# Two attention stages and a dense stage of a graph network: a product widened to 128 rows, a table loaded ahead, work moved between engines

### Which function is being tuned?

```python
h = relu(layernorm(x) @ W_in + b_in)
for l in range(2):
    q, k, v = h @ Wq + bq, h @ Wk + bk, h @ Wv + bv      # 4 heads of 32
    e = edge_weight @ We                                  # (12500, 1) @ (1, 128)
    alpha = sum(q[tgt] * (k[src] + e), head) / sqrt(32)
    a = softmax of alpha over the edges of one target
    out = segment_sum((v[src] + e) * a, tgt)
    x_r = h @ Wskip + bskip
    beta = sigmoid(concat([out, x_r, out - x_r]) @ Wbeta)
    h = h + relu(batchnorm(beta * x_r + (1 - beta) * out))
x = x + h                                                 # then the message network
```

### What does the change do?

It does five things. The edge weight's product with `We` uses 128 rows: `We` is zero but for its first row, and the edge weight's row is loaded into all 128 partitions. The first attention stage makes 13 early values instead of 10. Both attention stages run a one-element exponential ahead of the wait for the shifted scores, and a one-element sigmoid right behind the exponential. The first stage's ScalarE takes three values ahead of the exponential instead of four. In the second dense stage the look-ups read their index straight from the loaded table, in four batches of 25, with one copy of 25 row numbers a batch in place of 100 copies in and 100 out; and the two sums of each edge chunk move from VectorE to GpSimd.

```diff
@@ -376,7 +376,9 @@
                 pool.memset(w.power[:], -0.5).then_inc(ones_made, 1)
                 pool.memset(w.eps[:], EPS).then_inc(ones_made, 1)
                 pool.memset(w.two[:], 2.0).then_inc(ones_made, 1)
-                pool.wait_ge(ones_made, 7)
+                pool.memset(w.We[:], 0.0).then_inc(ones_made, 1)
+                pool.memset(w.spare[:], 0.0).then_inc(ones_made, 1)
+                pool.wait_ge(ones_made, 9)
                 pool.affine_select(out=w.ident[:], in_=w.ident[:], compare_op=ALU.not_equal, fill=1.0, base=0,
                                    pattern=[[-1, 128]], channel_multiplier=1).then_inc(ones_made, 1)
 
...
@@ -583,7 +585,8 @@
                     act.dma_start(w.We_col[:], a["L0_gnn_We"].rearrange("l o f -> f (l o)")).then_inc(later_loaded, 16)
                     act.dma_start(w.b1a[:], a["L1_gnn_b1a"].rearrange("(h f) -> f h", h=2)).then_inc(later_loaded, 16)
                     act.dma_start(w.b1b[:], a["L1_gnn_b1b"].rearrange("(f o) -> f o", o=1)).then_inc(later_loaded, 16)
-                act.dma_start(w.We[:], a["L0_gnn_We"].rearrange("l o f -> o l f")).then_inc(later_loaded, 16)
+                act.wait_ge(ones_made, 8)
+                act.dma_start(w.We[0:1], a["L0_gnn_We"].rearrange("l o f -> o l f")).then_inc(later_loaded, 16)
                 act.dma_start(w.b2b[:], a["L1_gnn_b2b"].rearrange("(o f) -> o f", o=1).to_broadcast([TILE, D])).then_inc(later_loaded, 16)
 
                 def make_xn(k):
...
@@ -689,9 +692,10 @@
         rows_stored, rows_stored2 = (ph.stored(n, 3) for n in ("rows_stored", "rows_stored2"))
         y_stored = ph.stored("y_stored", 4)
         src, src_loaded, src_row = ready.src, ready.src_loaded, w.src_row.rearrange("p c j -> p (c j)")
-        si, entry = ph.sb("si", [TILE, U, 1], I32), ph.sb("entry", [TILE, U, MAPW], I32)
-        looked_up = ph.loaded("looked_up", U)
-        m = Group(**{n: ph.stage(n + "_made") for n in "si row bn h2 turned rows xz sig y ystats".split()})
+        BATCH = 25
+        entry = ph.sb("entry", [TILE, 2, BATCH, MAPW], I32)
+        looked_up = ph.loaded("looked_up", 2)
+        m = Group(**{n: ph.stage(n + "_made") for n in "row bn h2 turned rows xz sig y ystats".split()})
         eyw, econt, eyb = (ph.sb(n, [128, 2, CH]) for n in ("eyw", "econt", "eyb"))
         eact = ph.sb("eact", [128, CH])
         hd, yd = edge.hd, edge.hs
...
@@ -789,26 +793,34 @@
 
                 last_node = pool.to_reg(NODES - 1)
 
+                pool.wait_ge(src_loaded, 16)
+
                 def look_up(k, q, r):
-                    pool.wait_ge(m.si, made(k))
-                    pool.wait_ge(m.row, made(k - U))
-                    pool.sem_inc(ph.seen, 1)
-                    pool.indirect_dma_start(entry[:, q], None, scratch.node_map, bass.IndirectOffsetOnAxis(si[:, q], 0),
-                                            bounds_check=last_node, oob_is_err=False).then_inc(looked_up[q], 16)
-
-                unrolled(NCHUNK, U, [(0, look_up)])
+                    batch, i = k // BATCH, k % BATCH
+                    if i == 0:
+                        pool.wait_ge(m.row, made(batch - 2))
+                        pool.sem_inc(ph.seen, 1)
+                    pool.indirect_dma_start(entry[:, batch % 2, i], None, scratch.node_map, bass.IndirectOffsetOnAxis(src[:, k:k + 1], 0),
+                                            bounds_check=last_node, oob_is_err=False).then_inc(looked_up[batch % 2], 16)
+
+                def edges_h(c, s, r):
+                    pool.wait_ge(e.bnw, made(c))
+                    pool.tensor_tensor(eyw[:, s], eyw[:, s], hd[:, at(c)], ALU.add).then_inc(e.hw, 1)
+                    pool.wait_ge(e.bn, made(c))
+                    pool.wait_ge(e.hw, made(c))
+                    pool.tensor_tensor(hd[:, at(c)], eact[:], hd[:, at(c)], ALU.add).then_inc(e.hn, 1)
+
+                unrolled(NCHUNK, U, [(0, look_up), (4, edges(edges_h))])
 
             @block.vector
             def _(dve):
                 batch_norm_scale(dve, w, 0, b)
 
-                def take_index(k, q, r):
-                    dve.wait_ge(m.row, made(k - U))
-                    dve.tensor_copy(si[:, q], src[:, k:k + 1]).then_inc(m.si, 1)
-
-                def take_row(k, q, r):
-                    dve.wait_ge(looked_up[q], 16 * r + 16)
-                    dve.tensor_copy(src_row[:, k:k + 1], entry[:, q, 0:1]).then_inc(m.row, 1)
+                def take_rows(k, q, r):
+                    batch = k // BATCH
+                    if k % BATCH == BATCH - 1:
+                        dve.wait_ge(looked_up[batch % 2], 16 * BATCH * (batch // 2 + 1))
+                        dve.tensor_copy(src_row[:, k - BATCH + 1:k + 1], entry[:, batch % 2, :, 0]).then_inc(m.row, 1)
 
                 def make_h2(k, q, r):
                     dve.wait_ge(m.bn, made(k))
...
@@ -832,13 +844,6 @@
                     dve.wait_ge(e.bn, made(c - 2))
                     dve.tensor_tensor_scan(eyb[:, s, ::-1], econt[:, s, ::-1], yd[:, at(c), ::-1], eyb[:, 1 - s, 0:1],
                                            ALU.mult, ALU.subtract).then_inc(e.yb, 1)
-
-                def edges_h(c, s, r):
-                    dve.wait_ge(e.bnw, made(c))
-                    dve.tensor_tensor(eyw[:, s], eyw[:, s], hd[:, at(c)], ALU.add).then_inc(e.hw, 1)
-                    dve.wait_ge(e.bn, made(c))
-                    dve.wait_ge(e.hw, made(c))
-                    dve.tensor_tensor(hd[:, at(c)], eact[:], hd[:, at(c)], ALU.add).then_inc(e.hn, 1)
 
                 def edges_y(c, s, r):
                     dve.wait_ge(e.sig, made(c))
...
@@ -851,9 +856,8 @@
 
                 dve.memset(eyb[:, 1, 0:1], 0.0).then_inc(e.init, 1)
                 dve.wait_ge(e.init, made(0))
-                dve.wait_ge(src_loaded, 16)
-                unrolled(NCHUNK, U, [(0, take_index), (3, take_row), (1, make_h2), (4, make_y), (5, ystats),
-                                          (2, edges(spread)), (4, edges(edges_h)), (7, edges(edges_y))])
+                unrolled(NCHUNK, U, [(7, take_rows), (1, make_h2), (4, make_y), (5, ystats),
+                                          (2, edges(spread)), (7, edges(edges_y))])
 
             @block.tensor
             def _(pe):
...
@@ -1198,10 +1202,10 @@
 
 
     U, C = 4, ECHUNK
-    EARLY = C if l else 10
+    EARLY = C if l else 13
     with phase(nc, f"att{l}") as ph:
         hd, hs = edge.hd, edge.hs
-        ew = ph.sb("ew", [1, U, CH])
+        ew = ph.sb("ew", [128, U, CH])
         qs, prod = ph.sb("qs", [128, 2, CH]), ph.sb("prod", [128, 2, CH])
         sel = ph.sb("sel", [128, C, 128])
         ind = ph.sb("ind", [128, 32])
...
@@ -1261,7 +1265,7 @@
                 def load_weight(k):
                     q = k % U
                     hold(sp, ph.seen, m.v, made(k - U))
-                    sp.dma_start(ew[:, q], weight_row(a, k)).then_inc(ew_loaded[q], 16)
+                    sp.dma_start(ew[:, q], weight_row(a, k).to_broadcast([128, CH])).then_inc(ew_loaded[q], 16)
 
                 def load_cont(k):
                     q = k % U
...
@@ -1431,12 +1435,15 @@
                     steps(C, [(0, source), (1, query), (1, value)])
                 else:
                     steps(C, [(0, query)])
-                    for k in range(4):
+                act.activation(w.spare[:, 1:2], w.spare[:, 0:1], ACT.Exp)
+                if l == 0:
+                    for k in range(3):
                         value(k)
                 act.wait_ge(shifted, 1)
                 act.activation(ex[:], run[:], ACT.Exp).then_inc(exps_made, 1)
+                act.activation(w.spare[:, 2:3], w.spare[:, 0:1], ACT.Sigmoid)
                 if l == 0:
-                    for k in range(4, EARLY):
+                    for k in range(3, EARLY):
                         value(k)
                 steps(C, [(0, late_value), (1, gate)])
 
...
@@ -1855,7 +1862,7 @@
         L = LAYERS
         w = Group(
             W_in=sb("W_in", [128, D]), Wq=sb("Wq", [128, L, D]), Wk=sb("Wk", [128, L, D]), Wv=sb("Wv", [128, L, D]),
-            Wskip=sb("Wskip", [128, L, D]), We=sb("We", [1, L, D]), We_col=sb("We_col", [128, L]), gate_h=sb("gate_h", [128, L, D]),
+            Wskip=sb("Wskip", [128, L, D]), We=sb("We", [128, L, D]), spare=sb("spare", [128, 4]), We_col=sb("We_col", [128, L]), gate_h=sb("gate_h", [128, L, D]),
             gate_out=sb("gate_out", [128, L, D]), heads=sb("heads", [128, D + 32]), blocks=sb("blocks", [128, D]), ident=sb("ident", [128, 128]), minus=sb("minus", [128, 128]),
             W1a=sb("W1a", [128, 2, 256]), W1b=sb("W1b", [128, 2, D]), W2a=sb("W2a", [128, 2, 256]),
             W2b=sb("W2b", [128, 2, D]), b_in=sb("b_in", [128, 1]), bq=sb("bq", [128, L]), bk=sb("bk", [128, L]),
```

More of the change, by code:

```diff
@@ L435, in make_gates @@
                     dve.wait_ge(loaded, LOADED)
-                    dve.wait_ge(ones_made, 8)
+                    dve.wait_ge(ones_made, 10)
                     for l in range(LAYERS):
@@ L531, in _ @@
```

(2 more changed lines are left out.)

### What does the profiler show before the change?

One profiled execution on the slowest core, in us unless ns is written; L12 is line 12 of the kernel. 1 busy time (PEld: TensorE's weight loads), 2 busy tenths in 40 slices (PEclk: granted clock), 3 DMA queues, 4 the chain that ended last, 5 costly groups with the idle time before them and its releaser, 6 DMA issues. The chain is left out here.

```text
span 2186.2 us, 31042 instructions
## 1 busy us (share of the span) xinstructions
PE 1943.1 (89%) x7584; PEld 1105.4 (51%) x7584; DVE 1611.9 (74%) x3468; ACT 1311.2 (60%) x2509; POOL 1218.4 (56%) x944
## 2 busy tenths in 40 slices
PE   3899999989999698889588789699999999699997
PEld 2444444444333344444333334477777777355554
DVE  6799999967699899999434489777777775455553
ACT  3688888862212577777333311588888885566662
POOL 7466665508870333333488423655555555788874
PEclk9899999999899899999789889799999999799999
DMA  6888888845221799999644225799999994644431
GB/s 176 257 259 259 260 258 254 253 146 113 54 56 40 240 369 369 360 365 367 218 122 122 76 90 192 276 360 346 341 348 341 343 315 131 179 127 124 125 99 25
DMA packets 283372, 478.33 MB, mean 219 GB/s; under 512 B 78551, under 2 KB 155236, under 8 KB 283070
## 3 DMA queue, kind: packets, MB, share of 16 engines
q1 hardware_dynamic: 232971, 443.20, 60.5%
q0 software_dynamic: 46400, 33.03, 7.2%
q10 hardware_dynamic: 3824, 0.13, 0.1%
HBM read 274.28 MB, written 202.55 MB: 218 GB/s over the span
## 5 line engine op out<-in xcount | busy, mean ns | idle before, releaser
L401 POOL DMA_INDIRECT first_x<-in_x,first_index x200 | 262.9, 1314 | 156.9 <-ACT first_xn L595 85.2
L796 POOL DMA_INDIRECT second_entry<-node_map,second_si x100 | 129.2, 1292 | 198.5 <-DVE src_row L811 168.8
L1030 POOL TENSOR_TENSOR last_xh<-hd 125x512 f32<-125x512 f32 x100 | 127.9, 1280 | 179.2 <-DVE last_x L1058 179.0
L1123 PE MATMUL last_psO<-W2b,last_hid 128*125 128x128 f32 x1600 | 190.9, 273 | 0.0
L1114 PE MATMUL last_psH<-last_g,W2a 128*128 128x500 f32 x400 | 185.6, 586 | 1.3 <-DVE last_hid L1076 1.3
L1123 PEld LDWEIGHTS last_psO<-W2b,last_hid 128*125 128x125 f32 x1600 | 182.4, 188 | 0.9 <-issue 0.9
L213 ACT ACTIVATE last_xn<-last_x,last_nb,last_rstd 125x128 f32<-125x128 f32 x400 | 164.0, 487 | 0.7 <-DVE last_nb L1070 0.7
L1165 POOL DMA_INDIRECT out<-elast_o,elast_ends x100 | 128.0, 1280 | 49.0 <-issue 44.0
L555 PE MATMUL first_psW<-first_h,W_in 128*128 128x500 f32 x300 | 153.5, 594 | 0.0
L1165 POOL DMA_INDIRECT node_map<-att_er,att_idx x100 | 130.0, 1300 | 33.9 <-issue 29.9
L1157 POOL DMA_INDIRECT att_rows<-h_rows,src_row x100 | 130.9, 1309 | 30.5 <-issue 29.9
(11 more groups left out here) (288 smaller groups left out, 5077.6 us busy)
## 6 DMA issues: line engine op xcount, KB each, us to landing
hd<-h_rows SPq DMA_DIRECT2D x50, 512.0 KB, 5.8
first_x<-in_x SPq DMA_DIRECT2D x99, 256.0 KB, 2.8
hd<-in_x SPq DMA_DIRECT2D x49, 512.0 KB, 7.0
hT<-first_h SPq DMA_DIRECT2D x100, 250.0 KB, 3.1
yT<-first_y SPq DMA_DIRECT2D x100, 250.0 KB, 2.3
yT<-second_y SPq DMA_DIRECT2D x50, 500.0 KB, 7.3
hd<-yT SPq DMA_DIRECT2D x50, 500.0 KB
h_rows<-second_rows SPq DMA_DIRECT2D x50, 448.0 KB, 7.5
```

Source lines behind the costliest of these rows:

```text
L401: pool.indirect_dma_start(x[:, to % X, j], None, a["x"], bass.IndirectOffsetOnAxis(index[:, end, r % 2, j:j + 1], 0), bounds_check=last_no ...
L796: pool.indirect_dma_start(entry[:, q], None, scratch.node_map, bass.IndirectOffsetOnAxis(si[:, q], 0), bounds_check=last_node, oob_is_err= ...
L1030: pool.tensor_tensor(xh[:, q % 4], xin(q), hin(q), ALU.add).then_inc(m.xh, 1)
L1123: last = pe.matmul(psO[q % 2][0:TILE, j * D:(j + 1) * D], tile_cols(hid[:, q % 4, h], j, False), w.W2b[:, h], start=(h == 0), stop=(h == 1))
```

### What were the times without the change?

| | before |
|---|---|
| median of 3 runs | 2191.03 us (2189.14 to 2195.44) |
| profiled execution, its own time | 2187.99 us |
| its span | 2186.2 us |
| TensorE (PE) busy | 1943.1 us, 89% |
| VectorE (DVE) busy | 1611.9 us, 74% |
| ScalarE (ACT) busy | 1311.2 us, 60% |
| GpSimd (POOL) busy | 1218.4 us, 56% |
| DMA, whole span | 478.33 MB, mean 219 GB/s |

### Did it help?

Faster: a run takes 0.88% less time than it did.

| | before | after |
|---|---|---|
| median | 2191.57 us (5 runs, 2189.14 to 2197.37) | 2174.16 us (5 runs, 2170.03 to 2177.06) |
| ratio, 95% interval | | 0.9912 (0.9895 to 0.9930) |
| span of the profiled execution | 2186.2 us | 2172.4 us |
| VectorE busy / GpSimd busy | 1611.9 / 1218.4 us | 1569.7 / 1302.8 us |

What follows compares the result with a forecast made beforehand. The prediction took TensorE at half clock to bound the first attention stage, DMA the second dense stage, gathers the other attention stage. Terms of 6, 2 and 2 us (10 us) plus 3 us led to 2178 us, range 2162 to 2186.

Steps and rivals of the forecast that it cites:

- the leading mechanism: First attention stage: products of 128 rows keep TensorE's granted clock at 1.00, where four records with two one-row ones had 0.50.
- Thirteen values in 21 us, spreading 6 us earlier: First attention stage: 13 x 4 x 0.41 = 21 us, ending near 576; spreading starts about 6 us earlier.
- The forecast's reading of the slow records: First attention stage's early values: a TensorE record at clock 0.50 takes 0.83 us (5.00/6).
- The exponential's table, 2.8 us: First attention stage: table loaded ahead takes some 2.8 us out of VectorE's 3.55 us wait; weights ready near 574.
- First spread products at full clock, 2 us: First attention stage: the first spread products run at full instead of half clock, worth some 2 us.
- Three chunks more out of the late loop, 2 us gained: First attention stage: three chunks leave the late loop, saving VectorE an operation of about 0.7 us in each: 2 us.
- Nothing in the second attention stage: Second attention stage: held by its gathers, so no gain expected there.
- The second dense stage, 3 us: Second dense stage: DMA engines full at 1.01; taking copies and adds from VectorE gives 3 us, mostly in the stage's ends.
- The forecast's other case: Second dense stage: if VectorE rather than the DMA sets the pace, 15 us more go; no chance of its own.
- The forecast's case for a loss: GpSimd's 50 adds, 64 us, hold up TensorE's edge products; half stays on the path, giving 2210 us; slower 0.06.

### Why was the prediction right, and which of its steps were not?

**The main cause.** The gain comes mostly from the 128 rows, which kept TensorE's clock up in the softmax stretch of the first attention stage. The kernel before alternated products of 128 rows with products of one row; TensorE was busy 5.00 of 5 us, and some 13 us after the first value product the granted clock fell to 0.50 (1.2 GHz). With 128 rows it stayed at 1.00 (2.4 GHz). The 128 rows and their wider loads added to the kernel before, and nothing else, took it from 2191.32 to 2178.06 us: 13.3 us by the medians, 10.5 us by the ratio (0.9952, 0.9938 to 0.9965), of the 17.4 us of the whole change. One row put back into the changed kernel took it from 2174.16 to 2199.86 us. Everything but the rows of that product was the same in the second pair, so it is shown and not argued that these rows cost the time. That they do it mostly by the clock is read from the traces. Here are four products of the kernel before, two ahead of the fall of the clock and two behind it:

```profile
557.69 1.10 PE L1342 MATMUL att_bank<-att_ew,We 1*128 1x500 f32 x2
558.72 1.10 PE L1341 MATMUL att_bank<-hs,Wv 128*128 128x500 f32 x2
...
572.53 2.03 PE L1342 MATMUL att_bank<-att_ew,We 1*128 1x500 f32 x2
574.49 2.04 PE L1341 MATMUL att_bank<-hs,Wv 128*128 128x500 f32 x2
```

From start to start a product of two records took 1.03 us ahead of the fall and 1.96 us behind it, where two products of 128 rows in turn take 0.84 us each. So the mix was slower at the full clock too, for a reason that no run shows. But at 1.03 us throughout, the twenty products would have ended some 20.7 us behind the first one, before the weights were ready (22.17 us behind it); it is the fall of the clock that held spreading until 27.65 us. The Trainium skill's page "TensorE: Matmul & The Clock Gate" (Part 1) has two levels of this clock, set by how busy the engine has recently been. The traces agree on the two levels. On "busy" the measurement decides: an engine that the profile shows busy without a gap ran at half clock, so the profile's busy share is not a sign that the clock is granted.

**The total.** Forecast were 2178 us (2162 to 2186) and 13 us of gain; measured were 2174.16 us and 17.4 us, or 13.8 us between the two traces. The direction, the range and the leading mechanism hold. That the sum came so near is in part luck, as its terms were off in both directions. By the traces the first attention stage gave 9.2 us from its first value product to the batch norm, where 10 were forecast; the second dense stage gave 5.0 for 3 and the second attention stage 4.2 for nothing, while the run lost 4.3 us ahead of the first value product, for which the forecast had no term.

- *Thirteen values in 21 us, spreading 6 us earlier.* The clock held, at 1.68 us a value, 21.8 us for thirteen. But TensorE waited another 1.70 us at the sixth value. ScalarE, in its fixed order, made the exponential and loaded the sigmoid's table (1.28 us) before it took the fourth value and freed its buffer. Spreading began 23.73 us behind the first value product instead of 27.65: 3.9 us, not 6. The forecast's reading of the slow records was also off: it divided 5.00 us by the 6 records that touch the window, 0.83 us, and from start to start they took 0.98 us. Its sum did not use that figure.
- *The exponential's table, 2.8 us.* VectorE's wait fell from 3.55 to 0.69 us, so the size is right, but its make-up is not. These two lines of ScalarE stand ahead of the exponential in the kernel before:

```profile
562.96 0.68 ACT L1415 ACTIVATE hs<-att_bank,bv 128x500 f32<-128x500 f32 x1 [1.39 <-PE att_bank L1342]
563.65 1.28 ACT L1437 ACT_TABLE_LOAD   x1
```

  The scores were ready at 562.05 us. ScalarE first waited 0.91 us for the fourth value, took it in 0.68 us, and then loaded the table in 1.28 us. With the 128 rows alone the fourth value came sooner, and VectorE's wait was already 2.20 us:

```profile
564.80 1.20 DVE L1552 TENSOR_TENSOR_SCAN att_fwd<-att_cont,att_ex 128x500 f32<-128x500 f32 x1 [2.20 <-ACT att_ex L1439]
```

  So 1.35 of the 2.86 us are the rows', and 1.51 the table's and the order's. The Trainium skill's page "ScalarE: Activation LUTs" (What ACT_TABLE_LOAD costs) gives some 1283 ns for the load, as the trace has it. In the changed kernel none of this shortens the stage directly, since the weights are ready 4.5 us before the values end.
- *First spread products at full clock, 2 us.* This held: their four records took 1.84 us instead of 3.70.
- *Three chunks more out of the late loop, 2 us gained.* The loop did become 2.5 us shorter. But with ten early values, and all else as in the changed kernel, the stage took 155.39 us from its first value product to the batch norm; with thirteen, 157.25. Spreading began 4.4 us later with thirteen, because the values and no longer the weights were the last to be ready. The forecast had about 2 us of this delay, values at 576 us against weights at 574, which would just have paid for the loop's gain; the longer values and the wait of 1.70 us made it more.
- *Nothing in the second attention stage.* It became 4.2 us shorter between its start and its weights in the two traces, but 1.7 us of that lie in the gathers and are no more than the scatter of the profiles (158.9 to 162.0 us). Behind the last gather every profile with 128 rows took 31.7 to 31.9 us, every one with one row 32.5 to 34.3 us, so 0.6 to 2.6 us are the rows'. This stage makes all of its values between the gathers, with the same product. In the ten microseconds before the last gather the clock was 0.66 in the kernel before and 1.00 in the kernel after:

```profile
1221.00:1231.00 10.00, 7.36 (x14) 3.40 (x14) 1.48 (x2) 2.41 (x3) 8.17 (x7) 0.66 0.32 94
```

```profile
1210.00:1220.00 10.00, 9.50 (x30) 4.51 (x29) 2.98 (x5) 4.76 (x7) 7.97 (x7) 1.00 0.44 121
```

  But in this stretch the clock does not go with the rows. It was 1.00 with the one row put back into the changed kernel, the first line here, and 0.83 with the 128 rows alone, the second:

```profile
1239.00:1249.00 10.00, 9.47 (x28) 3.95 (x27) 2.59 (x4) 4.30 (x6) 7.87 (x8) 1.00 0.46 133
```

```profile
1216.00:1226.00 10.00, 7.32 (x20) 3.95 (x21) 1.48 (x2) 2.49 (x4) 7.87 (x8) 0.83 0.35 94
```

  So how the rows save time in this stage stays open.

**The second dense stage, 3 us.** It gave about 5: by the two traces 5.0 us, and with this stage alone put back the kernel took 2179.35 us, 5.2 more. The three profiles with the changed stage and full traffic took 344.5 to 348.3 us for it, the three with the stage of before 349.5 to 351.7 us, so 5 is good to a few microseconds. By its records 60 us of VectorE's work left the stage (28.0 us of copies at 0.14 us each and 33.8 us of adds, less 1.7 us for the four larger copies). As records overlap, VectorE's busy time fell by 39.8 us (313.35 to 273.58 us), and its idle time took 35 us of that. That the DMA is full was only a part of the reason. Carrying 12.8 MB less, with every second chunk of y not stored, made the stage of the changed kernel 11.7 us shorter, where those bytes at 369 GB/s would be 35 us, and the DMA share stayed at 1.02 while the rate fell to 349 GB/s: the share alone does not say how much room there is. With less traffic TensorE was busy 28.14 of 30 us and ScalarE waited longer for it. DMA, TensorE and VectorE seem to stand close together in this stage, and freeing the third is worth little: 5.0 us with full traffic and 6.3 us with less (339.12 against 332.81 us). The forecast's other case, 15 us more if VectorE set the pace, did not come.

**The other side.** The forecast's case for a loss, that GpSimd's adds hold up TensorE's edge products, did not come: no wait in the trace is put down to either add. They took 1.24 and 1.59 us on average where VectorE had needed 0.67 and 0.68, but GpSimd had waited for ScalarE before them, 85 us in all. The second add took 1.59 to 1.62 us in the 24 cases where it ran beside one of VectorE's operations with two inputs, and 1.24 us in the one case where it did not.

**What the parts beside the rows and the second stage are worth.** The changed kernel with the second stage of before took 2179.35 us, the kernel before with 128 rows alone 2178.06 us; their intervals overlap, so the other parts together gain nothing that shows. In the traces the tables loaded ahead, with three values and not four ahead of the exponential, are worth some 3.1 us in the first attention stage (158.50 us without, 155.39 with them, both at ten early values, one profile each). The three values more take 1.9 of that back, and the run up to the first attention stage is 2.5 us longer.

**Still open.** All five profiles built on the changed kernel reach the first attention stage at 487.3 to 487.7 us, the three built on the kernel before at 484.2 to 485.2, one of them with the 128-row tiles. The difference is there by VectorE's 43rd record of statistics (61.6 to 61.7 against 63.7 to 64.3 us). The kernels differ there in one small memset and the waits on it; how that grows to 2.5 us was not tried. The 1.8 us more from the first score product to the first value product stand in three of these five profiles (71.6 to 71.9 us). The other two have 69.8 us, as before, and one of them differs from the changed kernel in nothing but the one row; so they are not a steady price of the change. Why products of one row lower the clock, and why the mix is slower ahead of the fall, was not tried either.

### What carries over to other kernels?

Look at the granted clock where TensorE is busy without a gap: a product of one row, mixed into full ones, cost half of the clock for all of them here, and the zero rows added to it cost no time of TensorE (0.84 us a product instead of 1.03 at the same clock). Their price was in the loads, 491.02 MB in the whole run of the changed kernel instead of 478.33. When work is moved into a waiting stretch, ask what ends last there afterwards: three values more filled the wait and ran over it. Do not take a DMA share of 1.0 for the only limit before less traffic has been seen to shorten the stage by what the bytes are worth; here it gave a third of that.

### What did the runs show that was not expected?

- The one-row product drew the clock down at different times in different executions of like code: spreading came 27.65 us behind the first value product in the kernel before, and 33.65 us in the same kernel with less traffic in a later stage. The clock fell some 13 us behind that product in the former, and 6 us behind it in the latter. There it stood at 0.51 in the window of 560 to 565 us:

```profile
560.00:565.00 5.00, 5.00 (x6) 1.50 (x6) 1.46 (x3) 1.31 (x2) 3.95 (x4) 0.51 0.09 5
```

- The DMA share was 1.02 at 349 GB/s as well as at 369 GB/s, in the same stage with the same kinds of transfers but for half of the bytes of each store of y.
